# Gathering the full-precision TensorE work of an attention step into four slots

## What was changed

On TensorE, the latent product of the next pair (`fuse_q`) goes from slot 2 to slot 1, where the whole first half of `attend` follows it (before: slots 0 and 1). The fused output weights go from slot 3 to slot 4, followed by the turning of units 0 to 3, two units to a bank (before: one unit and one bank in each of the slots 2 to 5). The first query of the next pair goes from slot 4 to slot 3. Four key blocks of the second half of `attend` stand together in slot 9 (before: 9 and 10). The other engines' lists follow; a bank of turned blocks is read out by two ScalarE copies.

```diff
 def slot_jobs(g, u):
-    names += ["m"] * (u == 2 and nxt) + ["n"] * (u == 3 and old)
+    names = ["n"] * (u == 4 and old) + names + ["m"] * (u == 1 and nxt)
     if nxt:
-        names += {4: ["a_0"], 5: ["b_0"], 12: ["a_1"], 13: ["b_1"]}.get(u, [])
+        names += {3: ["a_0"], 5: ["b_0"], 12: ["a_1"], 13: ["b_1"]}.get(u, [])
...
+    if u == 4 and g < PAIRS:
+        names += ["T_0", "T_1"]
# TensorE
+            def turn_block(g, i):
+                pe.wait_ge(exped, UNITS * g + 2 * i + 2)
+                o = open_job(g, f"T_{i}")
+                for x in range(2 * (i + 1)):
+                    h, j = x // (i + 1), x % (i + 1)
+                    mm = pe.transpose(o[:, x * P:(x + 1) * P], probs(2 * i + h)[:, j * P:(j + 1) * P], id32[:, :])
+                mm.then_inc(job_done, 1)
...
-                if u == 0 and old:
+                if u == 1 and nxt:
+                    fuse_q(g + 1, g)
+                if u == 1 and old:
                     start_attend0(g - 1)
-                    attend(g - 1, 0, 0, 2)
-                if u == 1 and old:
-                    attend(g - 1, 0, 2, 4)
-                if u == 2 and nxt:
-                    fuse_q(g + 1, g)
-                if u == 3 and old:
+                    attend(g - 1, 0, 0, 4)
+                if u == 3 and nxt:
+                    query(g + 1, 0, 0, g)
+                if u == 4 and old:
                     fuse_out(g - 1, g)
-                if u in (4, 5) and nxt:
-                    query(g + 1, 0, u - 4, g)
+                if u == 4:
+                    turn_block(g, 0)
+                    turn_block(g, 1)
+                if u == 5 and nxt:
+                    query(g + 1, 0, 1, g)
...
-                    attend(g - 1, 1, 0, 2)
-                if u == 10 and old:
-                    attend(g - 1, 1, 2, 4)
+                    attend(g - 1, 1, 0, 4)
# ScalarE
+            def put_down_block(g, i):
+                if i == 0 and g >= 1:
+                    act.wait_ge(att_done, 2 * g - 1)
+                o = job(g, f"T_{i}")
+                w = (i + 1) * P
+                act.activation(turned(2 * i, 0), laid(o[:, 0:w], i + 1), ACT.Copy)
+                act.activation(turned(2 * i + 1, 0), laid(o[:, w:2 * w], i + 1), ACT.Copy).then_inc(act_freed, 1)
...
-                if u == 2 and nxt:
+                if u == 1 and nxt:
                     latent_weights(g + 1, g)
...
-                if u == 3 and old:
+                if u == 2 and old:
                     round_attended(g - 1, 0)
+                if u == 4 and old:
                     round_n(g - 1, g)
-                if u in (4, 5) and nxt:
-                    copy_query(g + 1, 0, u - 4, g)
+                if u == 4:
+                    put_down_block(g, 0)
+                    put_down_block(g, 1)
+                if u in (3, 5) and nxt:
+                    copy_query(g + 1, 0, u // 4, g)
# VectorE
-                if u == 2 and old:
+                if u == 1 and old:
                     scale_attended(g - 1, 0)
+                if u == 3 and old:
+                    invert(g - 1, 1)
                 if u == 4 and old:
                     rest_of_n(g - 1, g)
-                    invert(g - 1, 1)
...
                     mask_unit(g, u)
-                    if u == 3 and g + 1 < PAIRS:
+                    if u == 1 and g + 1 < PAIRS:
                         latent_weights(g + 1, g)
```

More of the change, by code:

```diff
@@ L86, in slot_jobs @@
     pair, unit = turned_in(g, u)
-    names = [f"t{unit}_{c}" for c in range(pieces(unit))] if pair >= 0 and not far(pair, unit) else []
+    own = pair >= 0 and unit >= NEAR and not far(pair, unit)
+    names = [f"t{unit}_{c}" for c in range(pieces(unit))] if own else []
     nxt, old = g + 1 < PAIRS, g >= 1
     if g == 0:
-        names += {0: ["A_1"], 1: ["B_1"], 3: ["v_0", "v_1"]}.get(u, [])
-    names += ["m"] * (u == 2 and nxt) + ["n"] * (u == 3 and old)
+        names = {0: ["A_1"], 1: ["B_1"], 4: ["v_0", "v_1"]}.get(u, []) + names
+    names = ["n"] * (u == 4 and old) + names + ["m"] * (u == 1 and nxt)
     if nxt:
-        names += {4: ["a_0"], 5: ["b_0"], 12: ["a_1"], 13: ["b_1"]}.get(u, [])
+        names += {3: ["a_0"], 5: ["b_0"], 12: ["a_1"], 13: ["b_1"]}.get(u, [])
     if old:
         names += {6: ["o_0"], 7: ["o_1"], 8: ["o_2"], 14: ["o_3"], 15: ["o_4", "o_5", "o_6", "o_7"]}.get(u, [])
+    if u == 4 and g < PAIRS:
+        names += ["T_0", "T_1"]
     return names
@@ L104, in evictor @@
 def evictor(name):
+    if name[0] == "T":
+        return "act"
     if name[0] == "t":
@@ L153, in turned_at @@
 def turned_at(pair, unit):
+    if unit < NEAR:
+        return done_at(pair, f"T_{block_of(unit)}")
     return done_at(pair if unit < UNITS - LAG else pair + 1, f"t{unit}_{pieces(unit) - 1}")
@@ L591, in turn @@
                 pair, unit = turned_in(g, u)
-                if pair < 0 or far(pair, unit):
+                if pair < 0 or unit < NEAR or far(pair, unit):
                     return
@@ L661, in start_attend0 @@
             def start_attend0(n):
-                pe.wait_ge(act_freed, free_at(n, f"t{NEAR - 1}_0"))
+                pe.wait_ge(act_freed, free_at(n, "T_1"))
                 pe.wait_ge(far_moved[2], 12 * UNF * (n + 1))
@@ L674, in filler @@
                     query(0, 1, u, 0)
-                if g == 0 and u == 3:
+                if g == 0 and u == 4:
                     value_rows(0)
                     value_rows(1)
-                if u == 0 and old:
+                if u == 1 and nxt:
+                    fuse_q(g + 1, g)
+                if u == 1 and old:
                     start_attend0(g - 1)
-                    attend(g - 1, 0, 0, 2)
-                if u == 1 and old:
-                    attend(g - 1, 0, 2, 4)
-                if u == 2 and nxt:
-                    fuse_q(g + 1, g)
-                if u == 3 and old:
-                    fuse_out(g - 1, g)
-                if u in (4, 5) and nxt:
-                    query(g + 1, 0, u - 4, g)
+                    attend(g - 1, 0, 0, 4)
+                if u == 3 and nxt:
+                    query(g + 1, 0, 0, g)
+                if u == 4 and old:
+                    fuse_out(g - 1, g)
+                if u == 4:
[3 more added lines that the diff above has]
+                    query(g + 1, 0, 1, g)
                 if u == 6 and old:
@@ L884, in put_down @@
                 pair, unit = turned_in(g, u)
-                if pair < 0 or far(pair, unit) or evictor(f"t{unit}_0") != "act":
+                if pair < 0 or unit < NEAR or far(pair, unit) or evictor(f"t{unit}_0") != "act":
                     return
-                if unit == 0 and pair >= 1:
-                    act.wait_ge(att_done, 2 * pair - 1)
                 if unit == 12 and pair >= 1:
@@ L955, in extra @@
                     round_query(g, 1, 1)
-                if u == 3 and old:
+                if u == 2 and old:
                     round_attended(g - 1, 0)
+                if u == 4 and old:
                     round_n(g - 1, g)
-                if u in (4, 5) and nxt:
-                    copy_query(g + 1, 0, u - 4, g)
-                if u in (5, 6) and nxt:
-                    turn_query(g + 1, 0, u - 5)
+                if u == 4:
[3 more added lines that the diff above has]
+                    copy_query(g + 1, 0, u // 4, g)
+                if u in (4, 6) and nxt:
+                    turn_query(g + 1, 0, u // 5)
                 if 9 <= u <= 12:
@@ L1215, in put_down @@
                 c = pieces(unit) - 1
-                if pair < 0 or far(pair, unit) or evictor(f"t{unit}_{c}") != "dve":
+                if pair < 0 or unit < NEAR or far(pair, unit) or evictor(f"t{unit}_{c}") != "dve":
                     return
```

## The program it belongs to

```python
# x: 1024 tokens x 512; 32 heads; latent width 64, rope width 64
c_q = x @ w_q_down;  c_kv = x @ w_kv_down;  k_rope = rope(x @ w_k_rope)
q_lat = einsum('bhsd,hdr->bhsr', c_q @ w_q_up_nope, w_uk)       # per head
scores = (q_lat @ c_kv.T + rope(c_q @ w_q_up_rope) @ k_rope.T) / sqrt(192)
probs  = softmax(where(causal, scores, min))
out    = concat_heads((probs @ c_kv) @ w_uv) @ w_out
x = layernorm(x + out)
x = layernorm(x + x @ W_base.T + b + top2_of_8_lora_experts(x))
```

## The kernel as it stood

| | before |
|---|---|
| time, median of 3 | 686.65 us |
| profiled execution, its own time | 686.05 us |
| its span | 684.2 us |
| TensorE busy | 650.9 us (95%) |
| VectorE busy | 546.6 us (80%) |
| ScalarE busy | 468.4 us (68%) |
| GpSimd busy | 436.2 us (64%) |
| chain that ended last: TensorE | 65% of the span |

### One profiled run, no edit

How to read it: one execution, slowest core, us unless ns; L and a number is a source line. 1 busy time by engine, 2 the same in 40 slices (tenths; PEclk the granted TensorE clock), 3 DMA queues, 4 the chain that set the end, 5 groups by cost and what they waited for, 6 DMA issues and landing times.

```text
span 684.2 us, 11062 instructions
## 1 busy us (share of the span) xinstructions
PE 650.9 (95%) x3215; PEld 443.6 (65%) x3215; DVE 546.6 (80%) x1209; ACT 468.4 (68%) x1008; POOL 436.2 (64%) x390
## 2 busy tenths in 40 slices
PE   7977999999999999999999999999999999978995
PEld 3565666676767676767666676666666766544874
DVE  1598788888888888888888888888888888858665
ACT  2368777685858586868677777868595858555524
POOL 1007959686777868595959595868777686403551
PEclk9999999999999999999999999999999999999999
DMA  8466748375655657484837483747566554851003
GB/s 305 128 182 157 181 105 193 113 181 154 164 170 141 193 133 192 117 207 109 210 98 206 108 195 107 190 136 181 152 153 182 139 156 122 236 131 33 1 1 123
DMA packets 91514, 102.37 MB, mean 150 GB/s; under 512 B 13888, under 2 KB 74688, under 8 KB 91200
## 3 DMA queue, kind: packets, MB, share of 16 engines
q1 hardware_dynamic: 85696, 93.81, 52.1%
q10 hardware_dynamic: 5760, 7.87, 3.9%
HBM read 35.83 MB, written 2.23 MB: 56 GB/s over the span
## 4 chain that ended last, share of the span: by engine, by line
PE 65%; POOL 10%; DMA 6%; ACT 6%; issue 5%; DVE 5%; SPq 3%; ACTq 0%; POOLq 0%; DVEq 0%
PE bank_ps L606 15%; PE bank_ps L583 9%; PE bank_ps L585 7%; PE bank_ps L587 7%; DMA swp<-raw 4%; POOL raw L1085 3%; POOL swp L1081 3%; POOL raw L1082 3%; PE bank_ps L629 3%; PE bank_ps L630 3%; PE bank_ps L631 3%; PE bank_ps L723 2%; SPq L451 2%; PE bank_ps L564 2%; ACT far_sb L912 1%
## 5 line engine op out<-in xcount | busy, mean ns | idle before, releaser
L1209 DVE CUSTOM_DVE_ANT_0 bank_ps<-bank_ps,maskrow 128x128 f32<-128x128 f32 (+7 forms) x256 | 194.9, 762 | 79.0 <-PE bank_ps L587 77.6
L912 ACT ACTIVATE far_sb<-bank_ps,low_col 128x1024 f32<-128x1024 f32 (+3 forms) x128 | 121.7, 951 | 89.9 <-DVE low_col L1209 89.9
L606 PE MATMUL bank_ps<-turned,values 128*64 128x512 f32 (+3 forms) x768 | 142.8, 501 | 2.0 <-ACT turned L928 2.0
L583 PE MATMUL bank_ps<-key_hi,q_hi 128*128 128x512 f32 (+5 forms) x384 | 123.5, 376 | 10.2 <-ACT far_sb L912 5.7
L1227 DVE STREAM_TRANSPOSE far_sb<-far_sb 128x1024 f32<-128x1024 f32 (+3 forms) x124 | 127.8, 1040 | 0.5
L583 PEld LDWEIGHTS bank_ps<-key_hi,q_hi 128*128 128x128 f32 x384 | 66.4, 189 | 80.3 <-issue 53.2
L1081 POOL TENSOR_TENSOR swp<-swp,cos_sin 64x512 f32<-64x512 f32 x60 | 77.1, 1285 | 60.8 <-DMA swp<-raw 55.8
L585 PE MATMUL bank_ps<-key_lo,q_hi 128*128 128x512 f32 (+5 forms) x384 | 111.1, 343 | 0.0
L587 PE MATMUL bank_ps<-key_hi,q_lo 128*128 128x512 f32 (+5 forms) x384 | 110.8, 343 | 0.0
L1092 POOL TENSOR_TENSOR q_lo<-raw,q_hi 128x512 fp32r<-128x512 f32 x60 | 76.5, 1286 | 47.1 <-ACT q_hi L867 45.7
L606 PEld LDWEIGHTS bank_ps<-turned,values 128*64 128x64 f32 x768 | 48.6, 137 | 68.6 <-issue 61.8
(11 more groups left out here) (166 smaller groups left out, 1103.8 us busy)
## 6 DMA issues: line engine op xcount, KB each, us to landing
turned<-far_sb SPq DMA_DIRECT2D x192, 128.0 KB, 2.9
turned<-far_sb SPq DMA_DIRECT2D x180, 96.0 KB, 2.2
turned<-far_first SPq DMA_DIRECT2D x192, 56.0 KB, 2.3
qw_sb<-in_qw SPq DMA_DIRECT2D x16, 576.0 KB, 4.3
ow_sb<-in_ow SPq DMA_DIRECT2D x16, 576.0 KB, 6.2
att<-inv_rows SPq DMA_DIRECT2D x64, 128.0 KB, 3.2
swp<-raw ACTq DMA_DIRECT2D x120, 64.0 KB, 2.6
y<-in_x SPq DMA_DIRECT2D x1, 2048.0 KB, 12.2
```

The source lines that it names most:

```text
L583: pe.matmul(o, q_hi[:, h, qs], key_hi[:, h, keys], start=True, stop=False)
L606: mm = pe.matmul(bank_ps[R * h:R * h + R, ATT_BANK, s:], values[:, j, :], turned_keys(c, h, j), start=(j == 0), stop=(j == 4 * c + 3))
L912: act.activation(o, scores, ACT.Exp, scale=-1.0, bias=low_col[:, u:u + 1], accum_out=sum_col[:, u // 8, column(u):column(u) + 1]).then_inc ...
L1209: dve.tensor_tensor_reduce(out=o, in0=o, in1=maskrow[:, S - width(u):], scale=-SCALE, scalar=BIG, op0=ALU.add, op1=ALU.min, accum_out=low_ ...
```

## A guess before measuring

TensorE, 95% busy, was taken as the bound. Unit 6 about 3.1 us late, less 0.2 from joining slots 9 and 10, made 2.9 us in each of 14 steps, about 40 us; taking a little less gave 722 us, range 700 to 732.

## On the chip

Change in run time: +8.6%.

The changed kernel takes 744.35 us (median of 4 runs, 744.07 to 747.54) against 686.55 us: 57.8 us slower. The ratio of the means of the runs is 1.0858, 95% interval 1.0827 to 1.0888. Slower was forecast, but 722 us with a range up to 732.

The account below looks back on a forecast made before the run.

Parts of the forecast that it names:

- TensorE bounds the steady steps: Whole kernel: TensorE is 95% busy and sets the pace, one step of two heads lasting about 36.2 us.
- Fewer moves between full precision and the three-pass products save about 0.8 us a step: TensorE: gathering takes nine visits to four, leaving costs about 0.12 us each; 0.8 us a step saved, estimated.
- VectorE, held by ScalarE's roundings, delays unit 2's exponential and so unit 4's scores by 2.4 us: VectorE, held to about 363.2, then does remainders, turns and scaling in a row; unit 4's scores start near 366.9, not 364.48.
- Nothing in front of unit 1's exponential on ScalarE changes: ScalarE: this exponential still starts at 362.23 us, behind blocks of the last step; no added delay.
- Unit 4's scores wait for unit 2's exponential alone, and TensorE keeps its speed: TensorE before unit 4: only that exponential delays the scores, 2.4 us; no term for a query wait or clock.
- the 3.1 that the forecast has for unit 6: TensorE at unit 6, at 369.04 before: about 3.1 us late, with the saved switches ahead of it already swallowed.
- The backlog may shrink: Over the 14 steps: a possibly shrinking backlog, for which a little less than about 40 us was taken.
- The way to the other side, TensorE never starving, 672 us: ScalarE reaches unit 1 early enough, so 0.8 to 1.2 us a step stay saved: about 672 us; chance of faster 0.16.

## Review

### Why the prediction was right in direction and wrong in size

The main cause is that two results come too late for the new place of the next pair's first query, and both stand in front of unit 4's scores. The first is the rotary weights, which GpSimd rounds last in its list: the query, now in slot 3 and so ahead of unit 4 in TensorE's order, waits for them. The second is unit 2's exponential, which unit 4's scores need: VectorE's list was turned around for the query's latent weights, and it now idles for their roundings and does two turns before it can mask unit 2. Releasing both gave back 30.2 of the 57.8 us lost (744.35 to 714.17), while rounding GpSimd's weights earlier alone gave 7.3, and putting VectorE's turns ahead of the remainders alone gave 4.0. The query, its latent weights and their remainders moved alone in the old kernel, with nothing gathered, made it 25.3 us slower (711.40 against 686.08). No run put the query back in the changed kernel. Below, the head of a step is the stretch from its first score product of unit 0 to that of unit 6 (slots 0 to 5), averages are over the 14 steps between the first and the last, and the example is the head from 390.77 to 406.71 us in the trace of the changed kernel.

- **TensorE bounds the steady steps.** Right for the kernel before, where TensorE is busy 95% of the span. After the change its share is 89%, and it waits in the head of every one of the 14 steps.
- **Fewer moves between full precision and the three-pass products save about 0.8 us a step.** Five visits fewer at 0.12 us make 0.6; the rest of the 0.8 was an estimate. Only the part behind unit 6 can be read alone: from unit 6 to the next unit 0 a step took 25.34 us before and 25.19 after, 0.15 saved where 0.2 was forecast. The other savings would lie in slots 0 to 5, where the waits leave nothing to be read. Even the joined second half of the value product did not pay: with it split again the kernel was 4.1 us faster. VectorE stands 2.27 us behind the long block, where it stood 0.57 and 1.02 us before, and the work behind it comes late.
- **VectorE, held by ScalarE's roundings, delays unit 2's exponential and so unit 4's scores by 2.4 us.** The mechanism was right: VectorE idled 3.87 us at that place in the example. The Trainium skill, TensorE: Matmul & The Clock Gate, section Architectural detail, says that ScalarE and VectorE take their instructions strictly in order; the trace agrees, for the turns of units 14 and 15 stood behind the remainders although the last exponential they need was written by 391.0 us. The length of this chain was right too: from the start of unit 1's exponential to the end of unit 2's it took 4.61 us on average, where the forecast has 4.67 (from 362.23 to 366.9; its terms as they stand add up to 367.05). Only its start came later, as the next point says.
- **Nothing in front of unit 1's exponential on ScalarE changes.** This failed. That exponential started 4.28 us into the head before and 4.74 after, on average. With the joined slot 9 split again, and all else as changed, it started at 4.30: the join makes ScalarE late at the end of a step, and it is still late in the next head. In the example it is 5.21 us (395.98 - 390.77), since ScalarE also waits 0.61 us for GpSimd's rotation there; most steps have no such wait.
- **Unit 4's scores wait for unit 2's exponential alone, and TensorE keeps its speed (both implied in the sum).** This is the step that failed most: the forecast sum had no term for the query's wait and none for the clock, and so put both at nothing. In the old trace the rotary weights ended at 365.53 us and the query started at 365.63. After the change the query stood 2.17 to 2.53 us for them in 13 of the 14 steps, 30.9 us in 14 waits over the run. This hold was not a sum with the one by VectorE, for the two end almost together; what it added showed in the clock. Unit 4's scores came 3.26 us late (9.80 against 6.54 us into the head, on average) instead of 2.4: 0.46 of it from the late start of unit 1's exponential, and 0.45 because the scores began that much behind unit 2's exponential, nearly all of it in the six steps in which the query ran at a lower clock.
- **The clock.** TensorE waits for an exponential and then for GpSimd's weights, 1.09 and 2.25 us in the example, where it ran the query behind them at the lower of its two levels. The windows of the changed kernel's trace have the granted clock in the column PEclk behind the busy times. They are the example, its query alone, and the head of another step:
```profile
390.77:406.71 15.94, 12.18 (x63) 8.29 (x62) 8.79 (x27) 10.52 (x28) 14.58 (x15) 0.89 0.61 146
...
399.36:401.63 2.27, 2.27 (x6) 1.79 (x6) 1.82 (x10) 1.59 (x5) 1.68 (x2) 0.50 0.40 92
...
310.91:325.12 14.21, 11.03 (x63) 7.13 (x62) 8.78 (x27) 10.27 (x28) 12.90 (x14) 1.00 0.67 157
```
  At 0.50, which is 1.2 GHz, the query's products stood 0.43 us apart instead of 0.23; in this head that is 1.1 us (2.27 against 1.21 in the kernel before). The Trainium skill, TensorE: Matmul & The Clock Gate, section What's actually happening, names two states, 1.2 and 2.4 GHz; the trace agrees, with 0.50 over the query and 1.00 over the other head. In 10 of the 14 heads the mean granted clock was 0.80 to 0.90, and they lasted 15.05 to 16.92 us. In the other four it was 1.00, and they lasted 14.20 on average. Before, it was 1.00 in 13 of 14 heads, which lasted 10.92. So at full clock the new order costs 3.28 us a step, close to the 3.1 that the forecast has for unit 6, and the lower clock brings it to 4.1: about 0.8 us a step or 11 us over the run. That is an estimate, since the four heads at full clock are also free of the rarer delays. With GpSimd's weights early the heads at full clock were as long as these (14.26 us), but 10 of the 14 were at full clock.
- **The backlog may shrink.** It did not. The sum made 40.6 us (2.9 in each of 14 steps), and the forecast took 35; that is 5 of the 22 us that it fell short. Another 2 us are in the first step, which the sum left out: its head took 17.39 us instead of 14.55, and what follows gave 0.63 back.
- **The rest.** With both holds released the kernel was still 28 us slower than the old one, and with slot 9 split too 24.6. With both released the trace shows three shorter waits in the head, for unit 1's exponential, the latent remainders and the fused output's remainder: 7.6, 9.1 and 8.4 us over the run, or 25 together. Splitting slot 9 took the first down to 1.9 us and gave 3.5. That the other two make up most of the rest is read from the trace; no run took them away.
- **The way to the other side, TensorE never starving, 672 us.** It did not come: ScalarE reached unit 1 later than before, not earlier.

### What to carry to other kernels

Before work is moved ahead on a busy engine, list every semaphore that it waits for and ask when each came in the old trace: an input that was ready 0.1 us before its use is a limit, though the engine shows no idle time. Work between two dependent pieces is cover for the slower engines; moving it can take the cover away, and each engine's list then has to be re-ordered for the new place. Read a wait from many steps before one step is taken for all: the example here has a wait of 1.09 us where most heads have 0.36. When two late results lie side by side, undoing one shows little (7.3 and 4.0 us here) and undoing both shows the cause (30.2 us), so try them together before dismissing either.

### What was not expected of the hardware

TensorE's clock fell behind the waits of some steps and kept its level behind the same waits in others. In the changed kernel the query at 197.84 us followed waits of 0.38 and 2.26 us, and its next product came 0.57 us later, at a granted clock of 0.50. At 520.14 us it followed waits of 0.36 and 2.26 us, and its next product came 0.32 us later, at 1.00. Of the 14 queries four ran at 0.50 throughout and two in part (0.57 and 0.60).
